# Values instead of probabilities held stationary in the attention products of a two-layer audio tower

**Profile.** The page is one execution under the profiler, slowest core; times in us unless marked ns, Lnnn a source line. Parts: engine busy times, 40 slices in busy tenths (PEclk is TensorE's granted clock), DMA queues, the critical chain, the costliest instruction groups (busy, mean ns, idle before and its releaser), DMA issues. The chain is left out here.

```text
span 4328.4 us, 70491 instructions
## 1 busy us (share of the span) xinstructions
PE 3216.9 (74%) x23803; PEld 2551.7 (59%) x23804; DVE 2596.7 (60%) x7588; ACT 1594.8 (37%) x3152; POOL 2137.2 (49%) x2266
## 2 busy tenths in 40 slices
PE   5499999999968888888641367548777775999960
PEld 4377777777736666666531245436666664988860
DVE  5566767666646666666447951156767776355542
ACT  3144444444336666666410122112222221454430
POOL 0355666656344444444320027611476767766666
PEclk6599999999979999999755567769888886999985
DMA  5100100000063000000012024410011104666662
GB/s 156 35 20 18 23 18 19 21 18 23 4 262 139 1 1 1 1 1 1 6 42 79 0 46 90 93 53 1 15 35 33 35 31 122 216 209 205 203 188 58
DMA packets 230375, 273.12 MB, mean 63 GB/s; under 512 B 44138, under 2 KB 155626, under 8 KB 229994
## 3 DMA queue, kind: packets, MB, share of 16 engines
q1 hardware_dynamic: 184618, 206.62, 15.0%
q0 software_dynamic: 45440, 62.34, 6.5%
HBM read 129.17 MB, written 139.49 MB: 62 GB/s over the span
## 5 line engine op out<-in xcount | busy, mean ns | idle before, releaser
L2650 POOL DMA_INDIRECT pair_rows<-f_n,f_slots x384 | 378.9, 987 | 160.2 <-issue 108.8
L2662 POOL DMA_INDIRECT f_gath<-done_rows,f_slots x384 | 362.5, 944 | 173.6 <-issue 115.5
L418 POOL DMA_INDIRECT t_q_top<-q_rows,t_top_col x256 | 290.0, 1133 | 98.3 <-issue 71.1
L1182 POOL TENSOR_TENSOR w_qk<-w_t 128x512 f32<-128x512 f32 x128 | 162.7, 1271 | 325.3 <-DVE w_t L1456 325.3
L1382 ACT ACTIVATE w_probs<-w_masked,w_bias,w_root 128x128 f32<-128x128 f32 (+1 forms) x512 | 252.5, 542 | 103.8 <-DVE w_bias L1482 103.8
L572 PEld LDWEIGHTS t_sums<-t_v,t_probsT 128*102 128x102 f32 x2048 | 221.8, 178 | 42.6 <-issue 36.1
L733 ACT COPY t_probsT<-t_turned 128x408 f32<-128x408 f32 x256 | 126.9, 496 | 311.2 <-PE t_turned L559 311.2
L2740 PE MATMUL f_bank<-d_mid,d_inv 128*128 128x128 f32 x768 | 179.0, 331 | 71.9 <-ACT d_mid L2979 71.9
L572 PE MATMUL t_sums<-t_v,t_probsT 128*102 128x17 f32 x2048 | 222.2, 242 | 4.6 <-ACT t_probsT L733 4.0
L1478 DVE CUSTOM_DVE_ANT_0 w_masked<-w_bank,w_win_mask 128x128 f32<-128x128 f32 (+1 forms) x512 | 160.7, 352 | 105.5 <-PE w_bank L1278 105.5
L3402 DVE COPY f_hidT<-f_bank 64x512 f32<-64x512 f32 x160 | 109.3, 683 | 177.5 <-PE f_bank L2911 176.2
(11 more groups left out here) (437 smaller groups left out, 9061.8 us busy)
## 6 DMA issues: line engine op xcount, KB each, us to landing
pair_rows<-w_zeros SPq DMA_DIRECT2D x80, 512.0 KB, 6.6
f_xg<-pair_rows SPq DMA_DIRECT2D x160, 256.0 KB
done_rows<-f_yg SPq DMA_DIRECT2D x160, 256.0 KB
q_xT<-in_xT SPq DMA_DIRECT2D x32, 256.0 KB, 2.8
q_rows<-q_q SPq DMA_DIRECT2D x32, 256.0 KB, 2.8
t_xT<-in_xT SPq DMA_DIRECT2D x32, 256.0 KB, 2.7
t_x<-in_x SPq DMA_DIRECT2D x32, 256.0 KB, 2.9
sum<-r_zeros SPq DMA_DIRECT2D x16, 512.0 KB, 6.0
```

The source lines that it names most:

```text
L418: pool.indirect_dma_start(out=q_top[u][0:TOP, h * HD0:(h + 1) * HD0], out_offset=None, in_=dram["q_rows"], in_offset=bass.IndirectOffsetOn ...
L2650: pool.indirect_dma_start(out=keep.pair_rows[c], out_offset=bass.IndirectOffsetOnAxis(ap=slots[:, t * TOP_K + k:t * TOP_K + k + 1], axis=0 ...
L2662: pool.indirect_dma_start(out=gath[t % GATHERED][:, k, :], out_offset=None, in_=keep.done_rows[c], in_offset=bass.IndirectOffsetOnAxis(ap= ...
```

**Old kernel.**

| | us |
|---|---|
| median time of the runs | 4324.72 |
| profiled execution, its own time | 4330.14 |
| its span in the trace | 4328.4 |
| PE (TensorE matmul) busy | 3216.9 |
| PEld (weight load, overlaps PE) busy | 2551.7 |
| DVE (VectorE) busy | 2596.7 |
| POOL (GpSimd) busy | 2137.2 |
| ACT (ScalarE) busy | 1594.8 |

**Reference program.**

```python
B, L, D = x.shape                       # 32, 512, 128
hd = D // H                             # 8 heads of 16
k_top = max(1, int(L * TOP_FRAC))       # 102 queries of each head are kept
q = split_heads(x @ q_w + q_b); k = split_heads(x @ k_w + k_b); v = split_heads(x @ v_w + v_b)
_, top_idx = jax.lax.top_k(jnp.sum(q * q, axis=-1), k_top)
q = q * mask[..., None]                 # other queries are zero: they get the mean of v
probs = jax.nn.softmax(jnp.einsum('bhld,bhmd->bhlm', q, k) * scale, axis=-1)
attn = jnp.einsum('bhlm,bhmd->bhld', probs, v)
attn_out = attn.transpose(0, 2, 1, 3).reshape(B, L, D) @ o_w + o_b
h1 = _layernorm(x + attn_out, ln1_g, ln1_b)
h2 = _layernorm(h1 + jax.nn.relu(h1 @ f1_w + f1_b) @ f2_w + f2_b, ln2_g, ln2_b)
y = relu(conv_general_dilated(h2 + attn_out, conv_w)) # three taps, then a maximum over pairs of tokens
...
```

**Change tried.** The value sums are computed the other way round. The stationary operand is now the values of one head and one tile of 128 keys, padded to 32 columns (16 values, a one, 15 zeros); the moving operand is the transposed probabilities, 102 columns. Heads 2j + half with j = 0 to 3 write to four groups of 32 partitions, so that four neighbouring matmuls use four column groups of the array. They are issued in two lots of four heads in a turn (in place of eight lots of one head); the probabilities of all eight heads get buffers of their own. The result is transposed (values along partitions), so ScalarE copies it (`oT`) and TensorE turns it back with two transposes at the start of the next turn. `divide` moves behind the four `least_score` on VectorE; all four `rectify` are on ScalarE; `mark_place` is done for the sequence n instead of b, one turn ahead.

```diff
-        v1 = two("v1", [P, LT, H0, HD0 + 1])
+        v1 = two("v1", [P, LT, H0, 2 * HD0])
-        probsT = sb("probsT", [P, 2, LT, TOP])
+        probsT = sb("probsT", [P, H0, LT, TOP])
+        oT = sb("oT", [P, 2, TOP])
...
# TensorE
-                def sum_values(i, m):
-                    u, h = i % 2, HEADS[m]
...
-                    pe.wait_ge(probsT_ready, H0 * i + m + 1)
+                def sum_values(i, half):
+                    u = i % 2
...
+                    pe.wait_ge(probsT_ready, H0 * i + HALF_HEADS * (half + 1))
                     for t in range(LT):
-                        ins = nc.tensor.matmul(sums_bank[u][0:TOP, h * (HD0 + 1):(h + 1) * (HD0 + 1)],
-                                               probsT[:, m % 2, t, :], v1[u][:, t, h, :],
-                                               start=(t == 0), stop=(t == LT - 1))
+                        for j in range(HALF_HEADS):
+                            ins = nc.tensor.matmul(
+                                sums_bank[u][2 * HD0 * j:2 * HD0 * (j + 1), TOP * half:TOP * (half + 1)],
+                                v1[u][:, t, 2 * j + half, :], probsT[:, HALF_HEADS * half + j, t, :],
+                                start=(t == 0), stop=(t == LT - 1), skip_group_check=True)
+                            if t == LT - 1:
+                                ins.then_inc(oT_done, 1)
+
+                def turn_sums(i):
+                    pe.wait_ge(oT_ready, i + 1)
+                    for half in range(2):
+                        lo = 2 * TOP + P * half
+                        ins = nc.tensor.transpose(sums_bank[i % 2][0:TOP, lo:lo + P], oT[:, half, :],
+                                                  keep.ident[:, :])
                     ins.then_inc(o_done, 1)
# order of TensorE in a turn: before, after
-  score(b,0) down(f) turn_probs(b,0) project_keys(n) sum_values(b,0) turn_probs(b,1) place_outputs(o)
-  sum_values(b,1) score(b,1) turn_probs(b,2) turn_attention(o) mean_value(b) sum_values(b,2) turn_probs(b,3)
-  project_out(o) sum_values(b,3) turn_probs(b,4) turn_fused(f) project_values(n) sum_values(b,4)
-  turn_probs(b,5) convolve(f) sum_values(b,5) turn_probs(b,6) turn_h1(o) turn_queries(n) sum_values(b,6)
-  up(o,(0,1)) turn_probs(b,7) up(o,(2,3)) turn_pooled(f) sum_values(b,7)
+  score(b,0) turn_sums(o) down(f) project_keys(n) turn_probs(b,0) place_outputs(o) turn_probs(b,1)
+  score(b,1) turn_probs(b,2) turn_attention(o) mean_value(b) turn_probs(b,3) project_out(o)
+  sum_values(b,0) turn_probs(b,4) turn_fused(f) project_values(n) turn_probs(b,5) convolve(f)
+  turn_probs(b,6) turn_queries(n) turn_h1(o) turn_probs(b,7) up(o) turn_pooled(f) sum_values(b,1)
# ScalarE
+                def copy_oT(i):
+                    act.wait_ge(oT_done, H0 * (i + 1))
+                    nc.scalar.copy(oT[:, :, :].rearrange("p g r -> p (g r)"),
+                                   sums_bank[i % 2][:, 0:2 * TOP]).then_inc(oT_ready, 1)
# order of ScalarE in a turn: copy_kT(n) now stands before copy_probsT(b,0); at the end
-  copy_h1T(o) rectify(o,0) copy_probsT(b,7) rectify(o,2) copy_h(f)
+  copy_h1T(o) copy_probsT(b,7) rectify(o,0..3) copy_oT(b) copy_h(f)
# order of VectorE in a turn: before, after
-  divide(o) least_score(b,0..3) split(o) add_h1(f) statistics(f) mark_place(b,0..1) normalize_2(f) add_mean(o)
-  mark_place(b,2..3) least_score(b,4..7) mark_place(b,4..5) add_x(o) statistics(o) shift_v(n) mark_place(b,6)
-  normalize_1(o) mark_place(b,7) pool_pairs(f) spread_queries(n) rectify(o,1) rectify(o,3)
+  least_score(b,0..3) divide(o) split(o) add_h1(f) statistics(f) mark_place(n,0) normalize_2(f) add_mean(o)
+  least_score(b,4..7) add_x(o) statistics(o) shift_v(n) mark_place(n,1) normalize_1(o) mark_place(n,2)
+  pool_pairs(f) spread_queries(n) mark_place(n,3..7)
```

More of the change, by code:

```diff
@@ L328, in token_layer @@
         scores_done = [sem(f"scores_done{j}") for j in range(4)]
-        low_ready, probs_ready, probs_turned, probsT_ready, o_done = map(
-            sem, ("low_ready", "probs_ready", "probs_turned", "probsT_ready", "o_done"))
+        low_ready, probs_ready, probs_turned, probsT_ready, oT_done, oT_ready, o_done = map(
+            sem, ("low_ready", "probs_ready", "probs_turned", "probsT_ready", "oT_done", "oT_ready", "o_done"))
         inverse_ready, o_scaled, o_centred, part0_ready, rest_ready, part1_ready, parts_ready = map(
@@ L339, in token_layer @@
         h1_ready, h1_turned, h1T_ready, h1_shifted = map(sem, ("h1_ready", "h1_turned", "h1T_ready", "h1_shifted"))
-        ff_done, ff_act, ff_dve, y_done, z2_ready = map(sem, ("ff_done", "ff_act", "ff_dve", "y_done", "z2_ready"))
+        ff_done, ff_ready, y_done, z2_ready = map(sem, ("ff_done", "ff_ready", "y_done", "z2_ready"))
         fused_ready, fused_turned, fusedT_ready = map(sem, ("fused_ready", "fused_turned", "fusedT_ready"))
@@ L356, in token_layer @@
         ALL_WEIGHTS = 16 * len(loads)
-        CONSTS = 9
+        CONSTS = 11
         HEADS = (0, 2, 4, 6, 1, 3, 5, 7)
@@ L391, in _ @@
                     nc.gpsimd.memset(v1[u][:, :, :, HD0:HD0 + 1], 1.0).then_inc(const, 1)
+                    nc.gpsimd.memset(v1[u][:, :, :, HD0 + 1:], 0.0).then_inc(const, 1)
                 nc.gpsimd.memset(fusedT[:, 0:L + 2:L + 1], 0.0).then_inc(const, 1)
@@ L395, in _ @@
                 nc.gpsimd.memset(head_mask[:, :], -(float(HD0) ** -0.5)).then_inc(const, 1)
-                pool.wait_ge(const, 7)
+                pool.wait_ge(const, 9)
                 nc.gpsimd.affine_select(out=head_mask[:, :], in_=head_mask[:, :], compare_op=ALU.is_ge,
@@ L400, in _ @@
                                         channel_multiplier=1).then_inc(const, 1)
-                pool.wait_ge(const, 8)
+                pool.wait_ge(const, 10)
                 nc.gpsimd.affine_select(out=head_mask[:, :], in_=head_mask[:, :], compare_op=ALU.is_ge,
@@ L544, in score @@
                         if i >= 2:
-                            pe.wait_ge(ff_act, 2 * (i - 1))
-                            pe.wait_ge(ff_dve, 2 * (i - 1))
+                            pe.wait_ge(ff_ready, FC * (i - 1))
                     else:
@@ L562, in turn_probs @@
                     ins.then_inc(probs_turned, 1)
-                def sum_values(i, m):
-                    u, h = i % 2, HEADS[m]
-                    if m == 0:
+                def sum_values(i, half):
+                    u = i % 2
+                    if half == 0:
                         pe.wait_ge(v_ready, i + 1)
@@ L607, in turn_h1, with up @@
                     transpose(sums_bank[i % 2], h1[i % 2]).then_inc(h1_turned, 1)
-                def up(i, chunks):
+                def up(i):
                     pe.wait_ge(h1T_ready, i + 1)
-                    for c in chunks:
+                    for c in range(FC):
                         nc.tensor.matmul(score_bank[c][:, :], f1_w[:, c * P:(c + 1) * P], h1T[:, :],
@@ L615, in down @@
                 def down(i):
-                    pe.wait_ge(ff_act, 2 * (i + 1))
-                    pe.wait_ge(ff_dve, 2 * (i + 1))
+                    pe.wait_ge(ff_ready, FC * (i + 1))
                     if i:
@@ L650, in turn @@
                         score(b, 0)
+                    if o is not None:
+                        turn_sums(o)
                     if f is not None:
                         down(f)
-                    if b is not None:
-                        turn_probs(b, 0)
                     if n is not None:
@@ L657, in turn @@
                     if b is not None:
-                        sum_values(b, 0)
-                        turn_probs(b, 1)
+                        turn_probs(b, 0)
                     if o is not None:
@@ L662, in turn @@
                     if b is not None:
-                        sum_values(b, 1)
+                        turn_probs(b, 1)
                         score(b, 1)
@@ L669, in turn @@
                         mean_value(b)
-                        sum_values(b, 2)
                         turn_probs(b, 3)
@@ L674, in turn @@
                     if b is not None:
-                        sum_values(b, 3)
+                        sum_values(b, 0)
                         turn_probs(b, 4)
@@ L681, in turn @@
                     if b is not None:
-                        sum_values(b, 4)
                         turn_probs(b, 5)
@@ L686, in turn @@
                     if b is not None:
-                        sum_values(b, 5)
                         turn_probs(b, 6)
+                    if n is not None:
+                        turn_queries(n, b, f)
                     if o is not None:
                         turn_h1(o)
[L691 to L696, removed]
                     if b is not None:
@@ L699, in turn @@
                     if o is not None:
-                        up(o, (2, 3))
+                        up(o)
                     if f is not None:
@@ L703, in turn @@
                     if b is not None:
-                        sum_values(b, 7)
```

(61 more changed lines are left out.)

**Forecast.** The prediction took TensorE as the bound of the first stage: 3.9 us less work a turn, less about 1.3 us of new waits, is 2.6 us, times 32 turns 83 us, giving 4242 us, range 4195 to 4295.

**After the run.** Run time went up by 1.3%.

The changed kernel takes 4384.41 us, a median of four runs (4378.78 to 4388.09); the kernel before took 4326.4 us beside it (4324.46 to 4333.89). The ratio is 1.013, with a 95% interval of 1.0112 to 1.0147: the change costs 58 us where 83 us of gain were forecast.

A forecast was written before the change was run, and what follows sets the result against it.

The forecast's parts named there:

- 83 us of gain: Whole kernel: 2.6 us saved in each of 32 first-stage turns, giving 4242 us.
- the normed rows arrive 7.8 us after the projection: First stage, before the transposes of the normed rows: rows come 7.8 us after the projection; work left between covers about 7.5 us.
- a wait of 0.4 us for the rows: TensorE ahead of the transposes of the normed rows: 0.4 us of wait stays there each turn.
- a forecast of 2.2 us: Value products on TensorE after the change: 1.8 us of moving columns, 2.2 us a turn with weight loads.
- 6.5 us for the products before: Value products on TensorE before the change: eight lots of 0.81 us, 6.5 us a turn.
- the forecast 3.9: TensorE work saved a turn: 6.5 us of products become 2.2 us, plus 0.4 us for transposes and switch of grouping.
- that for the key copy: TensorE's wait for the key copy before the placing: 0.4 us a turn.
- That for the rectifications on ScalarE (0.5): Wait ahead of the next score: four rectifications on ScalarE end at 3.9 us, against 3.4 us of matmuls, so 0.5 us.
- 3.4 us of matmuls: TensorE work from the start of the up matmuls to the next score, claimed to last 3.4 us.
- 28.3 (30.92 - 2.6): Settled first-stage turn: 30.92 us before, less a net saving of 2.6 us.
- 1.3 were forecast: New TensorE waits in a turn, about 1.3 us in all, taken off the 3.9 us of saved work.
- The rival that was named: Value products: float32 column groups don't run side by side, transposes and waits cost 0.8 us a turn, 4350 us; slower 0.10.

**Why the prediction was wrong.**

**Main cause.** The prediction took TensorE as the bound of the stage and turned its saved time into a shorter turn, save for some waits. TensorE's time was saved, but a second bound stood right behind it: GpSimd's fixed list. Between the last layer norm of an older sequence (the second norm) and the layer norm of the projected rows (the first norm), it also issues four gathers of queries for a later sequence and adds a bias, 9.5 us in all. In the changed kernel the statistics of the first norm lay ready for 3.7 us until GpSimd took them up, and the normed rows came no sooner in the turn than before. With those four gathers moved to an idle stretch of GpSimd, and nothing else altered, the changed kernel took 4226.7 us instead of 4384.41; the same move in the kernel before gave 4320.95 us beside 4330.15. So the gain was held back by that list.

**The step that failed** is "the normed rows arrive 7.8 us after the projection". That was read off a turn in which GpSimd was ready just in time (it had waited 0.2 us for VectorE), and taken for a chain hanging on the projection alone. As soon as the projection came earlier, the other branch, through the second norm and GpSimd's list, ended last: the rows came 11.4 us after the projection (1033.55 - 1022.15). With the gathers out of the way it was 7.8 us again (644.46 + 28.00 - 664.71). The forecast was a wait of 0.4 us for the rows; TensorE stood idle for 5.15 us up to them (3.66 us for the pair maximum, which stands behind the first normalisation, and 1.49 us).

**Two costs made a gain of nothing into a loss.** TensorE's idle time brought the granted clock to 0.50 for the work behind it, 2.5 us a turn (8.50 against 6.02 us). With idle time filled by matmuls for nobody the kernel took 4331.0 us, 53 us less. The prediction had no term for the clock. And VectorE's marking of the queries' places, done one turn ahead by the change, waits 2.03 us for the placing matmuls, with the second normalisation behind it; with the first mark done behind that normalisation the kernel took 4347.63 us, 37 us less. The prediction named the moved marks nowhere. These two shares overlap and don't add up: sooner rows also mean less idle time.

**What was right, and what by luck.** Column groups do run side by side. A pass of 102 columns takes 26 ns in four column groups (0.84 us for 32); the convolution's passes of 512 columns, without groups, take 0.43 us each (2.60 us for six, from start to next start), which is 86 ns for 102 columns. The value products take 1.7 us a turn, against a forecast of 2.2 us. The Trainium skill gives up to 4 times for 32 columns in "TensorEngine Tiling (Array Packing)", section "Theoretical Speedup"; the trace shows 5.7 us falling to 1.7 us, 3.4 times, though here what moves and what is loaded changed places as well, so it is no test of that figure. The forecast had reckoned 6.5 us for the products before, from lengths of records that overlap what follows. With that and the 0.26 us by which the two added transposes hold up the feed-forward matmuls (1008.97 to 1009.23), the saving was 3.8 us and the forecast 3.9: two errors that cancel.

Of the forecast waits, that for the key copy was 0.52 us (forecast 0.4). That for the rectifications on ScalarE (0.5) didn't come: with the gathers moved the last of them ends 4.4 us after the up matmuls begin and the next score starts 4.7 us after them, where the forecast had counted 3.4 us of matmuls.

With the gathers moved the turn was 28.0 us, and the forecast was 28.3 (30.92 - 2.6). That is near, but not by its terms: TensorE was busy for 4.8 us less (25.53 from 30.33 us) where 3.9 were forecast, and its idle time grew by 1.9 us (2.47 from 0.59) where 1.3 were forecast. Part of the 4.8 us is the clock: the second score group of the turn took 2.05 us at a granted 0.51 before and 1.12 us there. And TensorE's work no longer sets this turn: one with a granted clock of 0.94 was as long. The rival that was named, columns not running side by side, did not happen; the kernel got slower by another way that the prediction didn't have.

The most telling wait of the profile would have misled: TensorE's 3.66 us for the pair maximum. With that maximum taken first, the time was not lower (4400.26 us), and the wait moved to the next step.

**What to carry to other kernels.**

Before time is taken from the busiest engine, look for waits of only a few tenths of a microsecond on the others at the point where its input is made: an engine that waits only 0.2 us at that point (here GpSimd) is a bound as soon as the busy one gets faster. Every branch into the late step has to be followed back, not only the one that ended last. Work in such a list that nobody needs in this turn (here gathers for a later sequence) belongs in the stretch in which that engine waits anyway. If a bound can't be lifted, idle time on TensorE is worth less than it looks, since the work behind it may run at half the clock.

**What the runs showed of the hardware.**

The clock also falls where TensorE isn't idle. In the kernel before, 96 bf16 matmuls of 16 columns take 2.56 us with TensorE busy throughout, and the score behind them is granted 0.51 and takes 2.05 us, not 1.12 (windows of the kernel before):

```profile
1027.80:1030.30 2.50, 2.50 (x99) 2.50 (x98) 1.47 (x6) 0.50 (x1) 1.22 (x2) 1.00 0.03 7
1030.30:1031.10 0.80, 0.80 (x15) 0.79 (x11) 0.62 (x2) 0.00 (x0) 0.70 (x1) 1.00 0.00 0
1031.10:1033.10 2.00, 2.00 (x10) 0.44 (x9) 2.00 (x3) 0.00 (x0) 1.83 (x2) 0.51 0.00 0
```

Between the 96 and the score stood a lot of value matmuls, eight passes of 17 columns. In the changed kernel, with the same 96 matmuls but no value matmuls behind them, the score at that place takes 1.12 us (turn from 1007.92). With the idle time filled it takes 2.05 us in one turn, without such value matmuls. With the gathers moved it takes 1.65 us in one turn (the one at a granted 0.94) and 1.12 us in the next. So the clock can fall there without a wait ahead of it, in some turns and not in others; what brings it down is not shown, since no run took these matmuls out alone.

Passes of float32 matmuls with 32 stationary columns in four column groups follow each other every 26 ns (0.84 us for 32), though each moves 102 columns; those with 102 stationary and 17 moving columns came every 0.08 to 0.11 us (0.65 to 0.88 us for 8).
